# Wide attention with one pair of maximum banks, four score banks and padded maximum rows

## The chip, the cores and the metric

One core of one Trainium2 chip. The metric is the device time of one execution in microseconds, as the median of the runs shown; a profiled execution of the same program gives the span, the busy times and the trace.

## The reference

Four blocks of attention and feed-forward work on 2048 rows of 128 features, 16 heads. The change is in block 2, an attention with 16 query heads of 64 dimensions and 4 key/value heads, each shared by four query heads:

```python
q = (x @ Wq).reshape(B, L, 16, 64); k = (x @ Wk).reshape(B, L, 4, 64); v = (x @ Wv).reshape(B, L, 4, 64)
q = q * cos + _rotate_half(q) * sin; k = k * cos + _rotate_half(k) * sin
attn = jax.nn.softmax(jnp.einsum('bqkgd,bskd->bkgqs', qg, k) * 64 ** -0.5, axis=-1)
out = jnp.einsum('bkgqs,bskd->bqkgd', attn, v).reshape(B, L, 1024) @ Wo
```

## The kernel before

**Projection** (`project_wide`, L672). 40 tiles of 128x512: 8 key tiles, then 32 query tiles. For each tile PE makes two float32 products, DVE multiplies them by cosine and sine (L806, L807), POOL adds the two (L827), ACT copies the sum to float16 (the high half, L771), and DVE subtracts that from the sum (the low half, L813). A key tile holds two key heads, 64 rows each; `places` (L718) writes them to separate slots, so each half takes two instructions of 64 rows. Eight DMAs (L742) copy each key head to the other 64 rows, so that two query heads, one on rows 0 to 63 and one on rows 64 to 127, can both meet it.

**Attention** (`wide_attention`, L831) runs 256 steps: 16 units (a key head g and a chunk of 512 queries) of 16 steps. PE's order of work is written out by hand in the loop at L1022; all other engines follow with loops of their own in the same order. In loop turn p, with s = p - 19:

- `max_pair(p, 0)` and `max_pair(p, 2)` (L954): scores of 128 queries against 512 keys for four heads j, two at a time on the two halves of the rows, three float16 products each (high by high, low by high, high by low, L963). The results rotate through three PSUM banks. DVE takes the maximum over the 512 keys of each with one reduction per head (`take_max`, L1117, L1121). They run 19 turns (a unit and `LEAD` = 3) ahead of the scores.
- `score_pair(s, 0)` and `score_pair(s, 2)` (L972): the scores transposed, 128 keys by 512 queries, three products per head (L979) and a fourth (L983) that subtracts the maximum: a 2-row product of a constant and `m_rows`, which holds the two float16 halves of minus the maximum, for head j on partitions 32j and 32j + 1. The banks are a ring of three (`claim`, L969), released by ACT's exponential (L1088), which writes `probs`. Heads go in the order 0, 1, 3, 2.
- `pv(s - 2)` (L992): four float32 products of 128 rows by 64 columns (L999), accumulated over a unit.
- once per unit: `turn` (L986), a transposition of the maxima, which ACT copies (L1056) and SP spreads with two DMAs (`put_rows`, L923, L926); `sum_up` (L1003) in step 2; the reciprocal on DVE in step 5 (L1140); `scale_out` on POOL in step 7 (L1162); `y` on PE (L1017) in step 9; `add_y` on POOL in step 10 (L1169).

The softmax's denominators are summed over keys as `probs` come: DVE adds heads 0 and 1, POOL heads 2 and 3 (`add_up`, L1102, L1113), both from SBUF. DVE's order in a turn is the four maxima of p, then the two additions of step s - 1; POOL waits only for ACT's exponentials of heads 2 and 3 of step s. Step 0 of a unit is not added, and the additions of step 1 overwrite `sums`, so they wait for the products of `sum_up` of the unit before.

```python
                if 0 <= s < STEPS:
                    score_pair(s, 0)
                if p < STEPS:
                    max_pair(p, 2)
                if 0 <= s < STEPS:
                    score_pair(s, 2)
                if s >= PV_LAG:
                    pv(s - PV_LAG)
```

So a turn of PE is maximum pair 0, score pair 0, maximum pair 2, score pair 2, values. The first 19 turns have no scores (the lead; the first 16 also make the value tiles, L1030), the last 19 steps no maxima (the tail). In `narrow_attention` (L338), which is not changed, DVE takes two heads' maxima with one reduction over two banks (L627).

Of the kernel before, what the change touches and what calls it, by code (L numbers as in the profile page):

```python
# [13 lines left out]
P = 128  # L14
# [5 lines left out]
LEAD = 5  # L20
FULL = TT - LEAD
# [650 lines left out]
def project_wide(nc, psum, name, xn, mean_w, wq, wk, rope, q_hi, q_lo, k_hi, k_lo, exp_scale):  # L672
# [6 lines left out]
    with ExitStack() as ctx:  # L679
# [30 lines left out]
        low_ready = sem("low_ready")  # L710
        twin_in = sem("twin_in")
# [6 lines left out]
        def places(t, q_part, k_part):  # L718

            n, c = tiles[t]  # L720
            at = slice(c * CW, (c + 1) * CW)
            if n < QJ:
                return [(slice(0, P), q_part[:, n, at])]
            low, high = slice(0, 64), slice(64, P)
            return [(low, k_part[low, 2 * (n - QJ), at]), (high, k_part[high, 2 * (n - QJ) + 1, at])]

        def parts_through(t):

            return sum(1 if n < QJ else 2 for n, c in tiles[:max(t, 0)])

        @block.sync
        def _(sp):
# [4 lines left out]
            sp.wait_ge(high_ready, parts_through(K_TILES))  # L737
            sp.wait_ge(low_ready, parts_through(K_TILES))
            for part in (k_hi, k_lo):
                for g in range(2 * KJ):  # L740
                    own, other = (slice(0, 64), slice(64, P)) if g % 2 == 0 else (slice(64, P), slice(0, 64))
                    sp.dma_start(part[other, g, :], part[own, g, :]).then_inc(twin_in, 16)  # L742
# [20 lines left out]
        def _(act):  # L763
# [59 lines left out]
        def _(pool):  # L823
            for t in range(len(tiles)):
                pool.wait_ge(turned_done, t + 1)
                after(pool, low_ready, parts_through(t - R + 1))
                nc.gpsimd.tensor_tensor(value[:, t % R, :], by_cos[:, t % R, :], by_sin[:, t % R, :],  # L827
                                        ALU.add).then_inc(value_ready, 1)


def wide_attention(nc, psum, name, xn, x, ident16, q_hi, q_lo, k_hi, k_lo, exp_scale, wv, wo, inv_dram):  # L831
# [10 lines left out]
    M_BANKS = 3  # L842
    S_BANK, S_BANKS = 3, 3
    O_BANK = 6
    J_ORDER = (0, 1, 3, 2)
    SUM_STEP, INVERT_STEP, SCALE_STEP, Y_STEP = 2, 5, 7, 9
    with ExitStack() as ctx:
# [15 lines left out]
        m_rows = sb("m_rows", [P, 2, CW], F16)  # L863
# [29 lines left out]
        for s in range(STEPS):  # L893
            p = s + OFF
            order += [("score", s, j) for j in J_ORDER]
# [23 lines left out]
        def _(sp):  # L919
# [22 lines left out]

            put_rows(0)
# [7 lines left out]
        def _(pe):  # L951
            PRODUCTS = ((q_hi, k_hi), (q_lo, k_hi), (q_hi, k_lo))

            def max_pair(p, j0):  # L954
                g, c, i = unit_of(p)
                qt, kc = i // CH, i % CH
                for t in (0, 1):
                    after(pe, max_taken, 4 * p + j0 + t - M_BANKS + 1)
                for k, (q, key) in enumerate(PRODUCTS):
                    for t in (0, 1):  # L960
                        j = J_ORDER[j0 + t]
                        rows = slice(64 * (j % 2), 64 * (j % 2) + 64)
                        mm = nc.tensor.matmul(psum[:, (4 * p + j0 + t) % M_BANKS, :],  # L963
                                              q[rows, 2 * g + j // 2, c * CW + qt * P:c * CW + qt * P + P],
                                              key[rows, g, kc * CW:kc * CW + CW], start=k == 0, stop=k == 2)
                        if k == 2:
                            mm.then_inc(max_ready, 1)
# [4 lines left out]
            def score_pair(s, j0):  # L972
                g, c, kt = unit_of(s)
                for j in J_ORDER[j0:j0 + 2]:
                    claim(("score", s, j))
                for k, (q, key) in enumerate(PRODUCTS):
                    for j in J_ORDER[j0:j0 + 2]:
# [934 lines left out]
```

## Time and profile before

| | us |
|---|---|
| median of 3 runs (lowest, highest) | 4688.14 (4686.64, 4690.13) |
| the profiled execution: its time, its span | 4693.13, 4691.3 |
| projection of block 2 in the span | 1685 to 1780 |
| lead of wide attention | 1780 to 1856 |
| steps with maxima and scores | 1856 to 3263 |
| tail and end of wide attention | 3263 to 3385 |

Over the span PE is busy 85%, DVE 70%, ACT 58%, POOL 22%; between 1856 and 3263 us PE is busy 1354 of 1407 us, DVE 919, ACT 634 and POOL 626. Rows of a timeline are single instructions or runs of equal ones; the second number is from the first's start to the last's end, and matmul records overlap, so the time of a stage is read from start to start.

### The profile page before, as it was taken

The page shows a single profiled execution, that of the slowest core. Times are in us where ns is not written, and L with a number is a line of the kernel's source. Part 1 is how long each engine was busy: PE and PEld are TensorE (multiplying, and loading weights), DVE is VectorE, ACT ScalarE, POOL GpSimd, SP SyncE. Part 2 cuts the span into 40 slices and gives each one's busy share as a digit, 9 for nine tenths or more (in the row PEclk, how much of TensorE's full clock was granted, in tenths as well). Part 3 has the DMA queues.
Part 4 walks back from the last instruction along what each step waited for, and adds up shares of the span by engine and source line. Part 5 has one row for each costly group of instructions (what it writes and reads, how often), then busy time and mean ns, then how long its engine had stood idle before and what let it go on. Part 6 is the DMA issues. An engine that isn't in the chain of part 4 may idle for free. (4 is left out here: it accounts for less than half of the span.)

```text
span 4691.3 us, 77238 instructions
## 1 busy us (share of the span) xinstructions
PE 3973.4 (85%) x30202; PEld 1332.7 (28%) x30202; DVE 3305.4 (70%) x4169; ACT 2735.1 (58%) x4923; POOL 1045.1 (22%) x793
## 2 busy tenths in 40 slices
PE   5888894688888777999999999999789688888687
PEld 2222232222222322222222222222244222222332
DVE  5999964399999177666666666666221399999288
ACT  2999992269999522444444444444323279999455
POOL 1000000100000042444344444444412100000055
PEclk6999996779999888999999999999989789999898
DMA  2000000110000010000000000000021100000030
GB/s 61 2 4 4 5 2 4 57 16 4 2 5 5 8 47 6 6 6 6 6 10 6 6 6 6 10 6 6 10 73 36 40 10 5 5 2 5 4 80 29
DMA packets 54348, 71.38 MB, mean 15 GB/s; under 512 B 20176, under 2 KB 32096, under 8 KB 53344
## 3 DMA queue, kind: packets, MB, share of 16 engines
q1 hardware_dynamic: 54000, 66.58, 5.4%
q8 instruction: 238, 3.90, 0.3%
q14 instruction: 110, 0.90, 0.1%
HBM read 55.41 MB, written 8.00 MB: 14 GB/s over the span
## 5 line engine op out<-in xcount | busy, mean ns | idle before, releaser
L627 DVE TENSOR_REDUCE att_tile_max<-psum 128x2 f32<-128x1024 f32 x1536 | 1745.8, 1212 | 67.3 <-PE psum L489 67.2
L609 ACT ACTIVATE att_probs<-psum 128x512 f32<-128x512 f32 x3072 | 1630.5, 597 | 111.2 <-PE psum L501 75.2
L1088 ACT ACTIVATE att_probs<-psum,exp_scale 128x512 f32<-128x512 f32 x1024 | 648.4, 684 | 755.5 <-PE psum L983 710.0
L520 PE MATMUL psum<-att_probs,v_ext 128*32 128x256 f32 x12288 | 984.9, 393 | 29.2 <-ACT att_o_sb L594 29.2
L1121 DVE TENSOR_REDUCE att_tile_max<-psum 128x1 f32<-128x512 f32 x1024 | 659.3, 686 | 473.5 <-PE psum L963 473.5
L489 PE MATMUL psum<-k_all,q_all 24*128 24x512 f16 x3072 | 627.7, 405 | 210.4 <-DVE att_tile_max L627 185.0
L1113 POOL TENSOR_TENSOR att_sums<-att_sums,att_probs 128x512 f32<-128x512 f32 x448 | 569.9, 1293 | 585.3 <-ACT att_probs L1088 585.3
L501 PE MATMUL psum<-q_all,k_all 26*128 26x512 f16 x3072 | 676.5, 388 | 3.7
L999 PE MATMUL psum<-att_probs,att_v_all 128*64 128x512 f32 x2048 | 504.4, 614 | 0.0
L665 POOL TENSOR_TENSOR att_o_sb<-att_o_sb,att_inverse_all 128x512 f32<-128x512 f32 x48 | 59.5, 1272 | 1576.7 <-DMA att_inverse_all<-inv 1576.7
L489 PEld LDWEIGHTS psum<-k_all,q_all 24*128 24x128 f16 x3072 | 145.7, 91 | 892.8 <-DVE att_tile_max L627 840.8
L520 PEld LDWEIGHTS psum<-att_probs,v_ext 128*32 128x32 f32 x12288 | 244.8, 108 | 381.4 <-issue 314.2
L1113 DVE TENSOR_TENSOR att_sums<-att_sums,att_probs 128x512 f32<-128x512 f32 x448 | 313.4, 740 | 47.6 <-ACT att_probs L1088 47.6
L1602 PE MATMUL psum<-expert_in,moe_w 128*128 (+1 forms) x512 | 261.3, 616 | 0.0
L963 PE MATMUL psum<-k_hi,q_hi 64*128 64x512 f16 x1024 | 203.0, 392 | 47.3 <-DVE att_tile_max L1121 41.6
L979 PE MATMUL psum<-q_hi,k_hi 64*128 64x512 f16 x1024 | 198.9, 380 | 51.5 <-ACT att_probs L1088 26.3
L1586 PE MATMUL psum<-moe_hidden,moe_w 128*128 128x512 f32 x384 | 202.9, 612 | 33.8 <-DVE moe_gated L1655 17.9
L501 PEld LDWEIGHTS psum<-q_all,k_all 26*128 26x128 f16 x3072 | 188.2, 91 | 85.2 <-ACT att_probs L609 62.5
L983 PE MATMUL psum<-att_m_rows,att_row_unit 2*128 2x512 f16 x1024 | 200.1, 387 | 0.0
L979 PE MATMUL psum<-q_hi,k_lo 64*128 64x512 f16 x1024 | 199.8, 379 | 0.0
L979 PE MATMUL psum<-q_lo,k_hi 64*128 64x512 f16 x1024 | 199.3, 378 | 0.0
L963 PE MATMUL psum<-k_hi,q_lo 64*128 64x512 f16 x1024 | 198.6, 383 | 0.0
(328 smaller groups left out, 3254.2 us busy)
## 6 DMA issues: line engine op xcount, KB each, us to landing
moe_gate<-gates_dram SPq DMA_DIRECT2D x64, 256.0 KB, 3.2
att_inverse_all<-inv SPq DMA_DIRECT2D x64, 128.0 KB, 2.9
moe_w<-in_l_w SPq DMA_DIRECT2D x24, 256.0 KB, 6.0
k_all<-k SPq DMA_DIRECT2D x36, 96.0 KB
q_all<-q SPq DMA_DIRECT2D x36, 96.0 KB
k<-proj_parts SPq DMA_DIRECT2D x12, 256.0 KB
q<-proj_parts SPq DMA_DIRECT2D x12, 256.0 KB
att_inverse_all<-inv SPq DMA_DIRECT2D x48, 64.0 KB
```

What stands on the lines that cost most here:

```text
L489: mm = nc.tensor.matmul(psum[:, 2 * (n % 2) + j - j0, :], q_all[rows, g * S + c * CW + qt * P:g * S + c * CW + qt * P + P], k_all[rows, g ...
L501: nc.tensor.matmul(psum[:, bank(("score", s, j)), :], k_all[rows, g * S + kt * P:g * S + kt * P + P], q_all[rows, g * S + c * CW:g * S + c ...
L520: mm = nc.tensor.matmul(psum[32 * j:32 * j + 32, O_BANK, at], v_ext[:, kt, 4 * g + j, :], probs[:, 4 * (s % SLOTS) + j, at], start=kt == 0 ...
L609: nc.scalar.activation(probs[:, 4 * (s % SLOTS) + j, :], psum[:, bank(("score", s, j)), :], ACT.Exp, scale=float(8 ** -0.5) / HALF_SCALE * ...
L627: nc.vector.tensor_reduce(tile_max[:, (p // TT) % 2, j0:j0 + 2, i // CH, i % CH], psum[:, 2 * (n % 2):2 * (n % 2) + 2, :], AX.X, ALU.max). ...
L963: mm = nc.tensor.matmul(psum[:, (4 * p + j0 + t) % M_BANKS, :], q[rows, 2 * g + j // 2, c * CW + qt * P:c * CW + qt * P + P], key[rows, g, ...
L979: nc.tensor.matmul(psum[:, bank(("score", s, j)), :], key[rows, g, kt * P:kt * P + P], q[rows, 2 * g + j // 2, c * CW:c * CW + CW], start= ...
L999: mm = nc.tensor.matmul(psum[at:at + 64, O_BANK + j // 2, :], v_all[:, kt, 64 * g:64 * g + 64], probs[:, 4 * (s % SLOTS) + j, :], start=kt ...
L1088: nc.scalar.activation(probs[:, 4 * (s % SLOTS) + j, :], psum[:, bank(("score", s, j)), :], ACT.Exp, scale=exp_scale).then_inc(ring_taken, 1)
L1113: engine.tensor_tensor(sums[:, j, :], before, probs[:, 4 * (s % SLOTS) + j, :], ALU.add).then_inc(added, 1)
L1121: nc.vector.tensor_reduce(tile_max[:, (p // TT) % 2, j, i // CH, i % CH:i % CH + 1], psum[:, n % M_BANKS, :], AX.X, ALU.max).then_inc(max_ ...
L1602: nc.tensor.matmul(psum[:, k % 4, :], w1[:, e, j * P:(j + 1) * P], t[:, bass.ds(c * CW, CW)], start=True, stop=True).then_inc(h_ready, 1)
```

## The change

Both query heads of a pair now find their key head through `key_at`; a key tile is stored whole (128 rows) in slot 0 and its swapped twin in slot 1, so each half of a key tile is one instruction. POOL makes the low halves of every fourth query tile. The maximum's rows stand on 64 partitions per head, two of them filled and the others zeroed once by a POOL memset (`m_rows`, twice as large), so the fourth product has 64 rows like the others; SP spreads them with four DMAs per unit. The maxima use one pair of banks, taken by one reduction over both; the scores use a ring of four banks. In PE's order the two score pairs follow one another, between the two maximum pairs, and heads go 0, 1, 2, 3. Two constants that nothing used are dropped. The diff, cut to its core:

```diff
-        def places(t, q_part, k_part):
...
+        def place(t, q_part, k_part):
             n, c = tiles[t]
             at = slice(c * CW, (c + 1) * CW)
+            return q_part[:, n, at] if n < QJ else k_part[:, n - QJ, 0, at]
+        def pool_takes(t):
+            return t >= K_TILES and t % 4 == 3
...
-                for rows, dst in places(t, q_hi, k_hi):
-                    nc.scalar.copy(dst, value[rows, t % R, :]).then_inc(high_ready, 1)
+                nc.scalar.copy(place(t, q_hi, k_hi), value[:, t % R, :]).then_inc(high_ready, 1)
...
             def low(t):
-                for k, ((rows, high), (rows, dst)) in enumerate(zip(places(t, q_hi, k_hi), places(t, q_lo, k_lo))):
-                    dve.wait_ge(high_ready, parts_through(t) + k + 1)
-                    nc.vector.tensor_tensor(dst, value[rows, t % R, :], high, ALU.subtract).then_inc(low_ready, 1)
+                if not pool_takes(t):
+                    dve.wait_ge(high_ready, t + 1)
+                    nc.vector.tensor_tensor(place(t, q_lo, k_lo), value[:, t % R, :], place(t, q_hi, k_hi),
+                                            ALU.subtract).then_inc(low_ready, 1)
...
                 nc.gpsimd.tensor_tensor(value[:, t % R, :], by_cos[:, t % R, :], by_sin[:, t % R, :],
                                         ALU.add).then_inc(value_ready, 1)
+                if t and pool_takes(t - 1):
+                    low(t - 1)
...
-    M_BANKS = 3
-    S_BANK, S_BANKS = 3, 3
+    S_BANK, S_BANKS = 2, 4
     O_BANK = 6
-    J_ORDER = (0, 1, 3, 2)
...
-        m_rows = sb("m_rows", [P, 2, CW], F16)
+        m_rows = sb("m_rows", [P, 2, 2, CW], F16)
...
                 for part in range(2):
-                    sp.dma_start(m_rows[part:P:32, u % 2, :],
-                                 max_rows[part * 16:part * 16 + 16, u % 2, :]).then_inc(rows_in, 16)
+                    for b in range(2):
+                        sp.dma_start(m_rows[part:P:64, u % 2, b, :],
+                                     max_rows[part * 16 + 8 * b:part * 16 + 8 * b + 8, u % 2, :]).then_inc(rows_in, 16)
...
             def max_pair(p, j0):
                 g, c, i = unit_of(p)
                 qt, kc = i // CH, i % CH
-                for t in (0, 1):
-                    after(pe, max_taken, 4 * p + j0 + t - M_BANKS + 1)
+                after(pe, max_taken, 2 * p + j0 // 2)
                 for k, (q, key) in enumerate(PRODUCTS):
-                    for t in (0, 1):
-                        j = J_ORDER[j0 + t]
+                    for j in (j0, j0 + 1):
                         rows = slice(64 * (j % 2), 64 * (j % 2) + 64)
-                        mm = nc.tensor.matmul(psum[:, (4 * p + j0 + t) % M_BANKS, :],
+                        mm = nc.tensor.matmul(psum[:, j % 2, :],
...
-                for j in J_ORDER[j0:j0 + 2]:
-                    rows = slice(32 * j, 32 * j + 2)
-                    nc.tensor.matmul(psum[:, bank(("score", s, j)), :], row_unit[rows, :], m_rows[rows, s // TT % 2, :],
-                                     start=False, stop=True).then_inc(ring_ready, 1)
+                for j in (j0, j0 + 1):
+                    rows = slice(64 * (j % 2), 64 * (j % 2) + 64)
+                    nc.tensor.matmul(psum[:, bank(("score", s, j)), :], row_unit[rows, :],
+                                     m_rows[rows, s // TT % 2, j // 2, :], start=False,
+                                     stop=True).then_inc(ring_ready, 1)
...
                     score_pair(s, 0)
+                    score_pair(s, 2)
                 if p < STEPS:
                     max_pair(p, 2)
-                if 0 <= s < STEPS:
-                    score_pair(s, 2)
...
-            def take_max(p, t):
+            def take_max(p, j0):
                 i = p % TT
-                j, n = J_ORDER[t], 4 * p + t
-                dve.wait_ge(max_ready, n + 1)
-                nc.vector.tensor_reduce(tile_max[:, (p // TT) % 2, j, i // CH, i % CH:i % CH + 1],
-                                        psum[:, n % M_BANKS, :], AX.X, ALU.max).then_inc(max_taken, 1)
+                dve.wait_ge(max_ready, 2 * p + j0 // 2 + 1)
+                nc.vector.tensor_reduce(tile_max[:, (p // TT) % 2, j0:j0 + 2, i // CH, i % CH], psum[:, 0:2, :], AX.X,
+                                        ALU.max).then_inc(max_taken, 1)
...
+            nc.gpsimd.memset(m_rows[:, :, :, :], 0.0).then_inc(consts_set, 1)
```

## Rows read from the trace of the kernel before

**Rows 1.** Timeline of one step (start us, us, engine, line, operation [idle before]):

```profile
2540.13 0.39 PE L963 MATMUL psum<-k_hi,q_hi 64*128 64x512 f16 x2
...
2540.79 0.38 PE L979 MATMUL psum<-q_hi,k_hi 64*128 64x512 f16 x2
...
2541.85 0.39 PE L963 MATMUL psum<-k_hi,q_hi 64*128 64x512 f16 x2
...
2542.78 0.39 PE L979 MATMUL psum<-q_hi,k_hi 64*128 64x512 f16 x2
...
2543.54 0.39 PE L983 MATMUL psum<-att_m_rows,att_row_unit 2*128 2x512 f16 x2
...
2543.86 1.94 PE L999 MATMUL psum<-att_probs,att_v_all 128*64 128x512 f32 x8
...
2543.96 1.27 ACT L1088 ACTIVATE att_probs<-psum,exp_scale 128x512 f32<-128x512 f32 x2 [0.74 <-PE psum L983]
...
2545.31 2.49 POOL L1113 TENSOR_TENSOR att_sums<-att_sums,att_probs 128x512 f32<-128x512 f32 x2 [3.11 <-ACT att_probs L1088]
...
2545.73 0.39 PE L963 MATMUL psum<-k_hi,q_hi 64*128 64x512 f16 x2
```

**Rows 2.** The same timeline, in the step after a sum of denominators:

```profile
2532.61 0.39 PE L963 MATMUL psum<-k_hi,q_hi 64*128 64x512 f16 x2
...
2532.75 2.36 DVE L1113 TENSOR_TENSOR att_sums<-att_probs 128x512 f32<-128x512 f32 x2 [2.87 <-PE psum L1008]
2532.80 3.44 POOL L1113 TENSOR_TENSOR att_sums<-att_probs 128x512 f32<-128x512 f32 x2 [15.91 <-PE psum L1008]
...
2536.20 2.49 POOL L1113 TENSOR_TENSOR att_sums<-att_sums,att_probs 128x512 f32<-128x512 f32 x2
...
2537.91 1.93 DVE L1113 TENSOR_TENSOR att_sums<-att_sums,att_probs 128x512 f32<-128x512 f32 x2
```

**Rows 3.** The page's groups by line: the narrow attention's maximum over two banks:

```profile
L627 DVE TENSOR_REDUCE att_tile_max<-psum 128x2 f32<-128x1024 f32 x1536 | 1745.8, 1212 | 67.3 <-PE psum L489 67.2
```

**Rows 4.** Timeline of the start of wide attention and of its lead:

```profile
1779.54 0.20 POOL L1171 MEMSET att_row_unit<- 128x128 f16 x1 [2.16 <-POOLq L35]
...
1784.36 0.61 PE L963 MATMUL psum<-k_hi,q_hi 64*128 64x512 f16 x2
...
1785.86 1.29 DVE L1121 TENSOR_REDUCE att_tile_max<-psum 128x1 f32<-128x512 f32 x2 [3.21 <-PE psum L963]
...
1851.01 1.27 SPq L926 DMA_DIRECT2D att_m_rows<-att_max_rows  x2
...
1853.07 0.39 PE L963 MATMUL psum<-k_hi,q_hi 64*128 64x512 f16 x2 [0.85 <-DVE att_tile_max L1121]
...
1853.91 1.29 DVE L1121 TENSOR_REDUCE att_tile_max<-psum 128x1 f32<-128x512 f32 x2 [0.39 <-PE psum L963]
...
1854.75 0.39 PE L963 MATMUL psum<-k_hi,q_hi 64*128 64x512 f16 x2 [0.85 <-DVE att_tile_max L1121]
```

**Rows 5.** Windows (us, busy of PE, PEld, DVE, ACT, POOL; PEclk; DMA share, GB/s):

```profile
1964.00:1968.00 4.00, 4.00 (x14) 1.04 (x12) 2.35 (x3) 1.41 (x3) 2.11 (x2) 0.50 0.00 0
987.00:1000.00 13.00, 11.94 (x148) 3.44 (x144) 12.96 (x12) 12.54 (x25) 0.00 (x0) 1.00 0.00 1
940.00:986.00 46.00, 34.91 (x136) 11.17 (x135) 45.70 (x43) 11.51 (x27) 0.00 (x0) 0.50 0.27 36
```

**Rows 6.** Timeline: the output product of one unit:

```profile
2573.73 1.98 PE L1017 MATMUL psum<-att_o_sb,att_w_o 128*128 128x512 f32 x4
```

**Rows 7.** Timeline of the tail, PE: value products of two steps that follow one another:

```profile
3285.52 1.94 PE L999 MATMUL psum<-att_probs,att_v_all 128*64 128x512 f32 x8
...
3290.47 1.94 PE L999 MATMUL psum<-att_probs,att_v_all 128*64 128x512 f32 x8
```

**Rows 8.** Groups by line: the low halves of the projection:

```profile
L813 DVE TENSOR_TENSOR q_lo<-proj_value,q_hi 128x512 f16<-128x512 f32 x32 | 22.7, 709 | 0.2
...
L813 DVE TENSOR_TENSOR k_lo<-proj_value,k_hi 64x512 f16<-64x512 f32 x16 | 18.6, 1160 | 0.2
```

More of the change, by code:

```diff
@@ L19 @@
 TT = S // P
-LEAD = 5
-FULL = TT - LEAD
 QK_BOUND = 2.0 ** 10
@@ L710, in project_wide @@
         low_ready = sem("low_ready")
+        pool_low_ready = sem("pool_low_ready")
         twin_in = sem("twin_in")
@@ L716, in project_wide, with lows @@
         block = ctx.enter_context(nc.Block())
-        def places(t, q_part, k_part):
+        def place(t, q_part, k_part):
             n, c = tiles[t]
             at = slice(c * CW, (c + 1) * CW)
[L722 to L729, printed above, removed]
+            return q_part[:, n, at] if n < QJ else k_part[:, n - QJ, 0, at]
+        def pool_takes(t):
+            return t >= K_TILES and t % 4 == 3
+        def lows(t, by_pool):
+            return sum(pool_takes(k) == by_pool for k in range(max(t, 0)))
         @block.sync
@@ L736, in _ @@
             sp.dma_start(sin[:, :], rope[1]).then_inc(tables_in, 16)
-            sp.wait_ge(high_ready, parts_through(K_TILES))
-            sp.wait_ge(low_ready, parts_through(K_TILES))
+            sp.wait_ge(high_ready, K_TILES)
+            sp.wait_ge(low_ready, lows(K_TILES, False))
             for part in (k_hi, k_lo):
-                for g in range(2 * KJ):
-                    own, other = (slice(0, 64), slice(64, P)) if g % 2 == 0 else (slice(64, P), slice(0, 64))
-                    sp.dma_start(part[other, g, :], part[own, g, :]).then_inc(twin_in, 16)
+                for n in range(KJ):
+                    sp.dma_start(part[64:P, n, 1, :], part[0:64, n, 0, :]).then_inc(twin_in, 16)
+                    sp.dma_start(part[0:64, n, 1, :], part[64:P, n, 0, :]).then_inc(twin_in, 16)
             sp.wait_ge(twin_in, 16 * 4 * KJ)
@@ L894, in wide_attention @@
             p = s + OFF
-            order += [("score", s, j) for j in J_ORDER]
+            order += [("score", s, j) for j in range(4)]
             if p % TT == 1 and 2 <= p // TT <= UNITS:
@@ L952, in _, with key_at @@
             PRODUCTS = ((q_hi, k_hi), (q_lo, k_hi), (q_hi, k_lo))
+            def key_at(key, g, j, first, n):
+                rows = slice(64 * (j % 2), 64 * (j % 2) + 64)
+                return key[rows, g // 2, (g + j) % 2, first:first + n]
             def max_pair(p, j0):
@@ L993, in pv @@
                 g, c, kt = unit_of(s)
-                pe.wait_ge(ring_taken, entry["score", s, J_ORDER[3]] + 1)
+                pe.wait_ge(ring_taken, entry["score", s, 3] + 1)
                 if kt == 0:
@@ L1019, in y @@
                 mm.then_inc(ring_ready, 1)
-            pe.wait_ge(consts_set, 2)
+            pe.wait_ge(consts_set, 3)
             for p in range(STEPS + OFF + PV_LAG):
@@ L1054, in copy_rows @@
                 act.wait_ge(ring_ready, entry["turn", u, 0] + 1)
-                after(act, rows_in, 32 * (u - 1))
+                after(act, rows_in, 64 * (u - 1))
                 nc.scalar.copy(max_rows[:, u % 2, :],
@@ L1079, in _ @@
                 if s < STEPS:
-                    for j in J_ORDER:
+                    for j in range(4):
                         act.wait_ge(ring_ready, entry["score", s, j] + 1)
-                        if j == J_ORDER[0] and s >= SLOTS:
+                        if j == 0 and s >= SLOTS:
                             old = s - SLOTS
@@ L1144, in _ @@
                 if p < STEPS:
-                    for t in range(4):
-                        take_max(p, t)
+                    take_max(p, 0)
+                    take_max(p, 2)
                     if p % TT == TT - 1:
```

28 lines of the change are left out of this document (18 added, 10 removed).

## The prediction

> **What bounds the kernel now.** I read the busy shares by stage first: in the steps with scores PE is busy almost all of the time, so the stage is read from PE. Then the timeline of one step, from start to start [rows 1]: maximum pair 0.66 us, score pair with its row products 1.06, maximum pair 0.66 and then 0.27 of waiting, score pair 0.76, row products 0.32, values 1.87; in all 5.60. The wait comes from the ring of three banks: the second score pair needs a bank that the step's first exponential must leave. The three product groups of a pair take 0.66, 0.22 each, and a group of row products would be 0.22 too; but 1.06 is 0.18 more than four groups, 0.76 is 0.10 more than three, and 0.32 is 0.10 more than one. So every passage between tiles of 64 rows and tiles of another shape costs some 0.10, five of them per step. Last I read where DVE and POOL add at the same time [rows 2], since the change moves these additions against each other.
>
> **The step after the change.** PE's own work: four pairs 2.64, two groups of row products 0.44, one passage 0.10 (values after the maxima), values 1.87: 5.05. That removes 0.27 of waiting and 0.28 of passages. It would be the new step if nothing else held PE; but the second maximum pair now writes the banks of the first, so it waits until DVE has reduced those, and DVE gets to that only after its two additions of the step before.
>
> When are these done? Score row products start at 1.32 after the step's start (0.66 + 0.66), the first exponential 0.42 later (2543.54 to 2543.96) at 1.74; two take 1.27, which puts them 0.59 apart and the third's end at 3.60. POOL starts 0.08 after the exponential it needs (2545.23 to 2545.31). In the kernel before, the head it needs first is the last of the four; in the order 0 to 3 it is the third, so POOL adds from 3.68 on, for 2.49, to 6.17 [rows 1]. DVE reduces the second maximum pair from 3.27 on at the earliest and comes to its additions at about 4.4, in the middle of that. In the trace they cannot overlap: two additions of DVE that meet POOL take 2.36 and POOL's two 3.44 instead of 2.49; and DVE's pair at 2537.91, which met POOL's pair running from 2536.20 to 2538.69, ended at 2539.84, 1.15 after POOL [rows 2]. So DVE's additions end at 6.17 + 1.15 = 7.32. The reduction over two banks has a mean of 1.21, one starting every 1.14 (1745.8/1536), so it starts 0.07 before the record ahead of it ends, at 7.25, and ends at 8.46 [rows 3]. PE starts 0.16 after the reduction that it waits for (half of 1.29 + 0.07 is 0.68, and 1853.91 + 0.68 to 1854.75) [rows 4]. The second maximum pair of the next step therefore starts at 8.62, the step after that 0.66 + 0.10 + 1.87 later, at 11.25. **Two steps take 11.25, one 5.62, as against 5.60**: the gain of 0.55 on PE is a new wait in front of the second maximum pair, 0.57 a step on average. Where DVE asks while POOL's first addition still runs, the two alternate as in the first case of [rows 2], and two steps are 0.16 shorter. Its bounds: 5.05 if nothing collides; 5.8 if each of the chain's handovers costs 0.1 more. I take 5.62, as every link has its own row.
>
> **The lead**, 19 turns with maxima alone. The reductions of one pair now keep PE from the next. The trace has the lead at both clocks: early a pair's start is 1.50 ahead of DVE (1784.36 to 1785.86), late 0.84 (1853.07 to 1853.91) [rows 4]. With 1.21 + 0.16 a pair takes 2.87 or 2.21. The 37 pairs from 1784.36 to 1854.75 took 70.4; at the lower clock they take 106, +36; if the clock rises as before, after 9 of them, 9 x 2.87 + 28 x 2.21 = 88, +17. I take **+36**: the narrow attention's lead, where PE also waits for such reductions, stayed at the granted clock 0.50 (1.2 GHz) between 940 and 986 [rows 5]. POOL's new memset is 16 times the row_unit memset of 0.20 [rows 4], so 0.2 to 3.2; nothing, because the first pair may come up to 1.6 later (it starts right after the memsets; the second, at 1784.36, comes 4.5 later than it and waits for the value weights).
>
> **Steps with a duty of their own**, 14 units. (a) Step 0 of a unit has no additions and those of step 1 wait for the sum, so steps 0 to 2 have no collision: 5.05 each and 0.5 of waiting in the first, 15.65 against 16.8, -1.15. (b) After the sum, the step from 2532.61 to 2540.13 took 7.52 and the next 5.60 [rows 1, 2]. Then, the score pairs go ahead while DVE, from 0.14 on, needs 2.29 for its additions beside POOL's; reduced at 3.64, second maximum pair at 3.80 instead of 2.42, next step 0.8 of waiting: 12.3 against 13.1, -0.8. (c) The output product adds 1.9 to PE [rows 6]; PE is not waiting for DVE then, and half of it goes into the wait: -0.9. (d) scale_out and add_y are POOL's too and put one more addition's length in front of DVE about once in two units each: +0.6. (e) Turn and reciprocal: 0.2 each, of both signs. Sum -2.3 a unit, **-32**; the loss at the lower clock after some sums (0.50 from 1964 to 1968 [rows 5]) is taken as unchanged. The four row DMAs instead of two add 1.27 on SP [rows 4], between the turn in step 14 and the first score of the next unit, 8 us later; SP has nothing else due there. If that cover went, PE would wait 1.27 once per unit, 20 in all.
>
> **The tail**, 19 steps without maxima: 4.95 before [rows 7], bound by the ring; after, 0.66 + 0.22 twice, 0.10, 1.87 = 3.73, as DVE does not wait for maxima and adds before POOL. 17 x 1.22 = 21, and 2 on the steps after the sum: **-23**.
>
> **The projection.** 16 low halves of 64 rows take 18.6 of DVE, 8 of 128 rows at 0.71 take 5.7 [rows 8], and DVE sets the pace there: -13. POOL makes 8 low halves more, of about 1.25 each like its additions (2.49 for two [rows 1]): between 0, if its slack holds them, and 10, if each is paid in full; I take +3, nearer the lower end, because DVE gives up 8 operations of 0.71 in exchange. Net **-10**.
>
> Sum: +36 - 32 - 23 - 10 = -29 (the ordinary step's 0.02 would be +3 and is left out). The profiled execution took 4693.1, which is 5.0 over the median: 4664 there, **4659** as a median.
>
> **Rivals.**
> *PE sets the step.* If DVE's additions do not collide (POOL's pair over before, or additions that do overlap), the step is 5.05: 237 steps at 0.55 less, 130, of which (a) is already counted with 16: some 114 less, 4545. [Rows 2] speak against it: each meeting of the two lengthened one of them.
> *The row products stay dear.* If padding does not remove the passages (their cause being the row products and not the shape), 1.32 becomes 1.42 and PE's own step 5.3; the two-step chain grows by 0.1 to 0.2, a step by up to 0.1, so +12 to +24 over some 237 steps: 4671 to 4683, about half of which can't be told from no change. For it speaks only that no row shows a 64-row product of this kind.
> *The clock falls.* PE now waits about 0.57 in each step, 1.4 after each sum. The kernel before had such waits only after the sum, and there the clock fell in some units: from 1964 to 1968 it is 0.50 [rows 5], and a pair is 1.50 ahead of DVE instead of 0.84 [rows 4]. Four microseconds at that clock lose 2 of products. Two more such stretches per unit lose 4 to 5 each, 62 in all: 4721, slower. It decides from 15 further stretches on. Against it: between 987 and 1000 the narrow attention runs at 1.00 with DVE busy 12.96 of 13 us [rows 5], so PE waits for DVE there and keeps the clock.
> The Trainium skill has this as a rule ("TensorE: Matmul & The Clock Gate", section on a second failure mode, cycling through PSUM banks): a matmul kernel that cycles through banks idles briefly between groups often enough for the clock to swing between half and full. By that rule this rival would be the likeliest; the trace shows it after sums and not in the narrow attention.
>
> **How the numbers follow.** The forecast has 0.55, the step set by PE 0.13, dear row products 0.15, the falling clock 0.17. About 0.2%, 9.4 us, is what a measurement can tell from no change. Of the forecast's 0.55, 0.08 lies within it (lead and special steps both at their worse ends), dear row products give 0.08 within, 0.06 faster, 0.01 slower: faster 0.66, same 0.16, slower 0.18. Own range of the forecast: 4610 (steps at 5.5, the lead's better end) to 4695 (special steps worth nothing). The range reaches on to 4721 and some lower, 4590 to 4725.
>
> **What would show it.** Right: L979's row products 0.22 after their products; PE's wait before L963's second pair, released by DVE; DVE's L1113 at a mean well above 0.74 us and steps that alternate, two in 11.2; lead about 106 long; tail steps 3.7. Wrong: steps of 5.05 with DVE additions of 0.68; a lead at clock 1.00 from the middle on (20 less); PEclk below 0.9 between 1900 and 3200; two steps of over 11.5.

## The result, and the profile after

The changed kernel takes 4619.51 us (median of 4 runs, 4615.98 to 4623.62) against 4687.39 for the kernel before in the same session: 67.9 less, a ratio of 0.9854 (95% interval 0.9839 to 0.987). The forecast was 29 less, 4659, with a range that holds the result. Direction and mechanism are as forecast; the sizes are not.

The page's groups of the kernel after (busy us, mean ns, idle time before and its releaser):

```profile
L1131 DVE TENSOR_REDUCE att_tile_max<-psum 128x2 f32<-128x1024 f32 x512 | 624.2, 1219 | 328.9 <-PE psum L975 328.9
...
L1124 DVE TENSOR_TENSOR att_sums<-att_sums,att_probs 128x512 f32<-128x512 f32 x448 | 500.2, 1157 | 6.2 <-ACT att_probs L1099 6.2
...
L975 PE MATMUL psum<-k_hi,q_hi 64*128 64x512 f16 x1024 | 204.9, 397 | 139.1 <-DVE att_tile_max L1131 127.0
```

The reduction has about the 1.21 taken from [rows 3]. DVE's additions went from a mean of 740 ns to 1157, and PE now waits 127 us in front of maximum pairs for DVE, some 35 of them in the lead. The timeline of two steps that follow one another shows how:

```profile
2537.12 0.39 PE L975 MATMUL psum<-k_hi,q_hi 64*128 64x512 f16 x2
...
2540.25 0.39 PE L975 MATMUL psum<-k_hi,q_hi 64*128 64x512 f16 x2 [0.58 <-DVE att_tile_max L1131]
...
2540.76 2.50 POOL L1124 TENSOR_TENSOR att_sums<-att_sums,att_probs 128x512 f32<-128x512 f32 x2 [2.36 <-ACT att_probs L1099]
...
2541.11 1.23 DVE L1131 TENSOR_REDUCE att_tile_max<-psum 128x2 f32<-128x1024 f32 x1 [0.92 <-PE psum L975]
...
2542.25 2.15 DVE L1124 TENSOR_TENSOR att_sums<-att_sums,att_probs 128x512 f32<-128x512 f32 x2
...
2542.87 0.39 PE L975 MATMUL psum<-k_hi,q_hi 64*128 64x512 f16 x2
...
2544.17 0.38 PE L994 MATMUL psum<-att_m_rows,att_row_unit 64*128 64x512 f16 x2
2544.33 1.21 DVE L1131 TENSOR_REDUCE att_tile_max<-psum 128x2 f32<-128x1024 f32 x1
2544.39 0.38 PE L990 MATMUL psum<-q_hi,k_hi 64*128 64x512 f16 x2
...
2545.60 0.39 PE L975 MATMUL psum<-k_hi,q_hi 64*128 64x512 f16 x2 [0.18 <-DVE att_tile_max L1131]
...
2548.22 0.39 PE L975 MATMUL psum<-k_hi,q_hi 64*128 64x512 f16 x2
```

POOL adds from 2540.76 to 2543.26. DVE's pair, begun at 2542.25, ends at 2544.40, 1.14 after POOL; the reduction ends at 2545.54, and the second maximum pair starts at 2545.60. The two steps take 2548.22 - 2537.12 = 11.10. The row product lies 0.22 from its neighbours: the passages on both sides of it are gone.

After a sum of denominators the step answers to [rows 2]:

```profile
2518.71 1.06 PE L1020 MATMUL psum<-att_sums,att_ones 128*32 128x512 f32 x8
...
2519.84 2.37 DVE L1124 TENSOR_TENSOR att_sums<-att_probs 128x512 f32<-128x512 f32 x2 [1.66 <-PE psum L1020]
2519.89 3.44 POOL L1124 TENSOR_TENSOR att_sums<-att_probs 128x512 f32<-128x512 f32 x2 [16.13 <-PE psum L1020]
...
2523.40 0.39 PE L975 MATMUL psum<-k_hi,q_hi 64*128 64x512 f16 x2 [1.15 <-DVE att_tile_max L1131]
```

The meeting of DVE and POOL is the same (2.37 and 3.44), but PE waits 1.15 for it, not 1.46 as in the kernel before:

```profile
2535.86 0.39 PE L963 MATMUL psum<-k_hi,q_hi 64*128 64x512 f16 x2 [1.46 <-DVE att_tile_max L1121]
```

The windows of the lead's 37 pairs and of all units, with the granted clock behind the busy times:

```profile
1772.46:1866.67 94.21, 59.00 (x254) 15.82 (x253) 45.92 (x40) 7.49 (x18) 0.00 (x0) 0.68 0.00 0
1870.00:3300.00 1430.00, 1330.27 (x9175) 439.94 (x9171) 1109.50 (x1014) 656.04 (x1102) 738.59 (x525) 1.00 0.02 7
```

Between 1870 and 3300 the clock never leaves 1.00 (2.4 GHz). In the kernel before it fell to 0.50 (1.2 GHz) after the sum in 6 of the 14 units that have such a sum and maxima, as from 1964 on in [rows 5]. In the lead it swings; a pair from the timeline at either level, answering to [rows 4]:

```profile
1795.97 0.39 PE L975 MATMUL psum<-k_hi,q_hi 64*128 64x512 f16 x2 [1.33 <-DVE att_tile_max L1131]
...
1796.83 1.23 DVE L1131 TENSOR_REDUCE att_tile_max<-psum 128x2 f32<-128x1024 f32 x1 [0.92 <-PE psum L975]
...
1798.11 0.61 PE L975 MATMUL psum<-k_hi,q_hi 64*128 64x512 f16 x2 [0.70 <-DVE att_tile_max L1131]
...
1800.90 0.61 PE L975 MATMUL psum<-k_hi,q_hi 64*128 64x512 f16 x2 [1.32 <-DVE att_tile_max L1131]
```

A pair takes 2.14 us at 1.00 and 2.79 at 0.50. Two tail steps (for [rows 7]), then the groups of the projection's low halves (for [rows 8]):

```profile
3251.95 1.94 PE L1011 MATMUL psum<-att_probs,att_v_all 128*64 128x512 f32 x8
...
3255.65 1.94 PE L1011 MATMUL psum<-att_probs,att_v_all 128*64 128x512 f32 x8
```

```profile
L811 DVE TENSOR_TENSOR q_lo<-proj_value,q_hi 128x512 f16<-128x512 f32 x24 | 21.8, 910 | 0.0
L811 DVE TENSOR_TENSOR k_lo<-proj_value,k_hi 128x512 f16<-128x512 f32 x8 | 5.4, 679 | 0.0
...
L825 POOL TENSOR_TENSOR q_lo<-proj_value,q_hi 128x512 f16<-128x512 f32 x8 | 9.2, 1156 | 0.7 <-ACT q_hi L769 0.7
```

Where the time went in us, from the starts of instructions in the two traces (units are counted from value product to value product, and the block ends where the next one's first product starts):

| part | before | after | difference | forecast |
|---|---|---|---|---|
| projection (norm's start to first maximum pair) | 129.5 | 120.8 | -8.7 | -10 |
| lead (to the first value product) | 86.6 | 110.5 | +24 | +36 |
| units 0 to 13 | 1333.3 | 1276.6 | -56.7 | units and tail: -55 |
| units 14 and 15 to the block's end | 186.5 | 158.7 | -27.9 | |

That is 69.3 in this block. The rest of the program, in which nothing was changed, is 7 shorter in this pair of profiles; the medians differ by 67.9.

### The profile page after: what moved, and what is told of

Its sections match the earlier page's. It is cut to its first block and busy times, and to the rows that moved or that the text cites. A ratio compares the mean times of both kernels' runs of the same rounds, so it can differ in the third digit from the quotient of the medians.

```text
span 4614.7 us, 76234 instructions
## 1 busy us (share of the span) xinstructions
PE 3865.6 (84%) x30202; PEld 1343.2 (29%) x30202; DVE 3446.1 (75%) x3641; ACT 2700.8 (59%) x4915; POOL 1111.2 (24%) x802
## 5 line engine op out<-in xcount | busy, mean ns | idle before, releaser
L625 DVE TENSOR_REDUCE att_tile_max<-psum 128x2 f32<-128x1024 f32 x1536 | 1745.4, 1212 | 66.3 <-PE psum L487 66.0
L1099 ACT ACTIVATE att_probs<-psum,exp_scale 128x512 f32<-128x512 f32 x1024 | 619.5, 688 | 679.4 <-PE psum L994 631.0
L1131 DVE TENSOR_REDUCE att_tile_max<-psum 128x2 f32<-128x1024 f32 x512 | 624.2, 1219 | 328.9 <-PE psum L975 328.9
L1124 POOL TENSOR_TENSOR att_sums<-att_sums,att_probs 128x512 f32<-128x512 f32 x448 | 616.7, 1399 | 445.4 <-ACT att_probs L1099 445.3
L1124 DVE TENSOR_TENSOR att_sums<-att_sums,att_probs 128x512 f32<-128x512 f32 x448 | 500.2, 1157 | 6.2 <-ACT att_probs L1099 6.2
L1666 DVE TENSOR_TENSOR moe_gated<-psum,moe_gate 128x512 f32<-128x512 f32 x64 | 43.7, 688 | 210.1 <-PE psum L1597 198.9
L975 PE MATMUL psum<-k_lo,q_hi 64*128 64x512 f16 x1024 | 200.0, 387 | 0.0
L1011 PEld LDWEIGHTS psum<-att_probs,att_v_all 128*64 128x64 f32 x2048 | 124.3, 136 | 249.8 <-issue 155.6
```

Source lines behind the costliest of these rows:

```text
L625: nc.vector.tensor_reduce(tile_max[:, (p // TT) % 2, j0:j0 + 2, i // CH, i % CH], psum[:, 2 * (n % 2):2 * (n % 2) + 2, :], AX.X, ALU.max). ...
L975: mm = nc.tensor.matmul(psum[:, j % 2, :], q[rows, 2 * g + j // 2, c * CW + qt * P:c * CW + qt * P + P], key_at(key, g, j, kc * CW, CW), s ...
L1011: mm = nc.tensor.matmul(psum[at:at + 64, O_BANK + j // 2, :], v_all[:, kt, 64 * g:64 * g + 64], probs[:, 4 * (s % SLOTS) + j, :], start=kt ...
L1099: nc.scalar.activation(probs[:, 4 * (s % SLOTS) + j, :], psum[:, bank(("score", s, j)), :], ACT.Exp, scale=exp_scale).then_inc(ring_taken, 1)
L1124: engine.tensor_tensor(sums[:, j, :], before, probs[:, 4 * (s % SLOTS) + j, :], ALU.add).then_inc(added, 1)
L1131: nc.vector.tensor_reduce(tile_max[:, (p // TT) % 2, j0:j0 + 2, i // CH, i % CH], psum[:, 0:2, :], AX.X, ALU.max).then_inc(max_taken, 1)
```

## Experiments

Theory: in an ordinary step the second maximum pair waits because DVE's additions meet POOL's and both take longer. Rival: it waits because one pair of banks makes DVE work serially, whatever POOL does.

**POOL's additions cut to 8 columns** (in 14 of a unit's 15 additions; the rest of those sums is left out).

```diff
-            engine.tensor_tensor(sums[:, j, :], before, probs[:, 4 * (s % SLOTS) + j, :], ALU.add).then_inc(added, 1)
+            n = CW if j < 2 or kt == 1 else 8
+            engine.tensor_tensor(sums[:, j, 0:n], before[:, 0:n], probs[:, 4 * (s % SLOTS) + j, 0:n],
+                                 ALU.add).then_inc(added, 1)
```

> The kernel after the change, with POOL's additions (heads 2 and 3) cut from 512 columns to 8 in 14 of a unit's 15 (the rest of those sums is left out); order, waits and semaphores are the same. Theory, the additions of DVE collide with POOL's: DVE's pair of additions goes from about 2.15 us back to 1.37, the wait in front of the second maximum pair goes, ordinary steps take 5.00 instead of two in 11.1, a unit about 84 instead of 91.4: about 105 us less, a span of about 4510. Rival, the wait comes from the single pair of maximum banks and DVE's serial order (reduction, additions, reduction) whatever POOL does: steps stay at 5.5 and the span within 10 us of 4615.

4531.17 in one run, a span of 4529.4. A group of its page and the first maximum pair of two steps in its timeline:

```profile
L1125 DVE TENSOR_TENSOR att_sums<-att_sums,att_probs 128x512 f32<-128x512 f32 x448 | 319.7, 756 | 33.2 <-ACT att_probs L1099 33.2
```

```profile
2541.22 0.39 PE L975 MATMUL psum<-k_hi,q_hi 64*128 64x512 f16 x2
...
2546.22 0.39 PE L975 MATMUL psum<-k_hi,q_hi 64*128 64x512 f16 x2
```

DVE's mean is 756 ns, near the 740 of the kernel before, and a step takes 5.00: the rival falls. The gain is 20 short of the forecast because a unit takes 85.6, not 84: two steps per unit stay at 5.55. In front of them DVE's additions meet the full-size work that POOL kept, `scale_out` and `add_y`, and take 2.35: the collision once more, where it was not cut.

**DVE's additions between its reductions.** Nothing is left out; only the place in DVE's order changes, in all steps but those with a unit's first additions.

```diff
                     take_max(p, 0)
+                early = 1 <= s <= STEPS and s % TT != 2
+                if early:
+                    for j in (0, 1):
+                        add_up(dve, nc.vector, s - 1, j, dve_added)
                     take_max(p, 2)
...
-                if 1 <= s <= STEPS:
+                if 1 <= s <= STEPS and not early:
```

> The kernel after the change, with DVE's two additions of the step before moved from behind its second reduction to between the two reductions (except the first additions of a unit, which wait for the sum). Nothing is left out. By the collision theory POOL adds from 3.7 us after a step's start to 1.2 in the next, so DVE's pair at 1.9 to 3.3 meets nothing: 1.37 long, no wait before either maximum pair, steps of 5.00, only the two or three steps after the sum as now: 85 to 100 us less than the changed kernel, a median of 4520 to 4535. Rival, collision matters little and the second pair waits because DVE has too much to do between the pairs: additions between the reductions delay the second one even more, and the time stays or grows by up to 0.2 a step, 4620 to 4665.

4539.66, ratio 0.9674 (0.9658 to 0.969). Its timeline of one step:

```profile
2532.05 0.39 PE L975 MATMUL psum<-k_hi,q_hi 64*128 64x512 f16 x2
...
2534.06 1.28 DVE L1124 TENSOR_TENSOR att_sums<-att_sums,att_probs 128x512 f32<-128x512 f32 x2
...
2534.44 0.38 PE L975 MATMUL psum<-k_hi,q_hi 64*128 64x512 f16 x2
...
2535.70 2.50 POOL L1124 TENSOR_TENSOR att_sums<-att_sums,att_probs 128x512 f32<-128x512 f32 x2 [2.50 <-ACT att_probs L1099]
...
2537.05 0.39 PE L975 MATMUL psum<-k_hi,q_hi 64*128 64x512 f16 x2
```

DVE is done at 2535.34, before POOL begins: 1.28 and 2.50, neither lengthened, and a step of 5.00. From the first value product to the next stage 1353.6 us pass instead of 1435.2. The same work in another order gives 82 us there, and 80 in the median, where 85 to 100 was expected. Two steps per unit are not clean: DVE's additions still meet POOL's behind the sum (7.11) and its `scale_out` (5.79).

**Padding alone, and the change without it.**

```diff
 # the kernel before; ring, banks and order unchanged; m_rows, its DMAs, memset and waits as in the change
...
-                    rows = slice(32 * j, 32 * j + 2)
+                    rows = slice(64 * (j % 2), 64 * (j % 2) + 64)
```

> The kernel before the change with the padded row products alone (64 rows, four row DMAs, the memset); three maximum banks, three score banks and the order stay. Theory, passages of 0.10 us: the first exponential starts 0.10 earlier, so the second score pair's bank comes 0.10 earlier, and the second pair loses its 0.10 too: a step of 5.40 instead of 5.60, 237 steps, some 47 us less, 4640; tail steps 4.95 to about 4.75. Rival, the shape does not matter: 4687, steps of 5.60.

4636.56, ratio 0.9875 (0.9856 to 0.9893). The third score products, the row products and the values of one step in its timeline:

```profile
2558.48 0.39 PE L981 MATMUL psum<-q_hi,k_lo 64*128 64x512 f16 x2
2558.69 0.39 PE L985 MATMUL psum<-att_m_rows,att_row_unit 64*128 64x512 f16 x2
2559.02 1.94 PE L1002 MATMUL psum<-att_probs,att_v_all 128*64 128x512 f32 x8
```

Steps take 5.39 (forecast 5.40), tail steps 4.74 (4.75). Padding by itself gives 55 of the whole change's 68 us. The reverse, in the changed kernel:

```diff
 # the kernel after, with m_rows, its DMAs and waits as before the change, no memset
...
-                    rows = slice(64 * (j % 2), 64 * (j % 2) + 64)
+                    rows = slice(32 * j, 32 * j + 2)
```

> The kernel after the change with the old row products (2 rows of a 32-row tile, two row DMAs, no memset); all else stays. Theory, the passage between tiles of 64 rows and another shape costs 0.10 us: each step has three passages more than now, clean steps go from 5.00 to 5.3, and the chain through POOL's third head starts 0.3 later per two steps: two steps 11.4 instead of 11.1, some 36 us more, 4650 to 4660. Rival, the passages hide in PE's wait for DVE: two steps stay at 11.1, 0 to 10 us more. Rival, the row products cost the same in both shapes: no difference anywhere, the tail steps too (3.70).

4654.62, ratio 0.9918 (0.9902 to 0.9935), 35 more than the changed kernel by the medians, 30 by the two ratios, inside the forecast, but not by its steps. A row product and its neighbours:

```profile
2621.32 0.38 PE L988 MATMUL psum<-q_hi,k_lo 64*128 64x512 f16 x2
2621.63 0.39 PE L992 MATMUL psum<-att_m_rows,att_row_unit 2*128 2x512 f16 x2
2621.95 0.39 PE L988 MATMUL psum<-q_hi,k_hi 64*128 64x512 f16 x2
```

0.31 and 0.32 instead of 0.22. There are four such passages in a step with maxima, not three: PE's own step is 5.42 (5.00 + 4 x 0.105), the tail's, with three, 4.02. But two ordinary steps of the first unit take 11.10 to 11.21, not 11.4: most of the passages hide in the wait for DVE. From the first value product on the trace is 28 us longer: 6 in the tail and 1.6 in each unit, in the steps in which PE waits little (step 1 has 5.42 instead of 5.00). The lead with its first steps of scores is 10 longer in this trace, most of it at the clock 0.50 behind the last pair of the lead, and the projection 3.6 shorter.

**The lead on two pairs of banks.**

```diff
+        def max_bank(n):
+            return O_BANK if n < 2 * OFF and n % 2 else 0
-                after(pe, max_taken, 2 * p + j0 // 2)
+                n = 2 * p + j0 // 2
+                after(pe, max_taken, n - 1 if n < 2 * OFF else n)
...
-                        mm = nc.tensor.matmul(psum[:, j % 2, :],
+                        mm = nc.tensor.matmul(psum[:, max_bank(n) + j % 2, :],
```

> The kernel after the change, with the 38 maximum pairs of the lead alternating between banks 0, 1 and the two banks of the values (free until the first values); the units keep one pair. Theory, the lead grew because with one pair of banks PE's products and DVE's reduction of a pair take turns (2.14 us a pair at the granted clock 1.00, 2.79 at 0.50): with two pairs they overlap, a pair takes what DVE takes, 1.21, or what PE takes with the value projection at the low clock, up to 1.7: the lead goes from 110 to 55 to 70 us, the median to 4565 to 4580. Rival, the lead is set by its clock swinging or by the value projections: it stays above 100 us, within 10 of 4619.

4569.43, ratio 0.9742 (0.9727 to 0.9757). The window of its lead:

```profile
1769.35:1830.00 60.65, 52.05 (x345) 17.31 (x345) 50.73 (x46) 13.69 (x29) 2.49 (x2) 0.95 0.02 7
```

The lead takes 60.7 instead of 110.5, and the units are those of the changed kernel. With the second pair of banks DVE reduces almost without a break (50.73 of 60.65 us), and the clock is 0.95 in the mean, after its first rise 1.00. So the swinging clock was no cause of its own: it went when PE and DVE no longer took turns.

**The second maximum pair between the score pairs again.**

```diff
                     score_pair(s, 0)
-                    score_pair(s, 2)
                 if p < STEPS:
                     max_pair(p, 2)
+                if 0 <= s < STEPS:
+                    score_pair(s, 2)
```

> The kernel after the change, with the second maximum pair back between the two score pairs; four score banks, one pair of maximum banks and padded rows stay. By the collision theory the second reduction and so DVE's additions come earlier (about 1.9 us after the second maximum pair starts) and POOL's come later (2.5 after it), so they overlap by half a microsecond at most; PE then waits for the first reduction in front of the second pair instead: steps of 5.3 to 5.5 without alternation, 10 to 50 us less, 4570 to 4610. Rival, the side-by-side order is what lets the first reduction end in time: steps of 5.7 or more, over 4650.

4726.55, ratio 1.0073 (1.0058 to 1.0089): the expectation of a faster kernel is refuted, by over 100 us. Three places of its timeline, a step without additions, one with them, and the wait in step 13 of a unit:

```profile
2457.01 0.39 PE L975 MATMUL psum<-k_hi,q_hi 64*128 64x512 f16 x2
...
2457.88 1.23 DVE L1132 TENSOR_REDUCE att_tile_max<-psum 128x2 f32<-128x1024 f32 x1 [1.06 <-PE psum L975]
...
2459.16 0.39 PE L975 MATMUL psum<-k_hi,q_hi 64*128 64x512 f16 x2 [0.46 <-DVE att_tile_max L1132]
...
2462.65 0.39 PE L975 MATMUL psum<-k_hi,q_hi 64*128 64x512 f16 x2
...
2516.60 2.36 DVE L1125 TENSOR_TENSOR att_sums<-att_sums,att_probs 128x512 f32<-128x512 f32 x2
2517.08 3.00 POOL L1125 TENSOR_TENSOR att_sums<-att_sums,att_probs 128x512 f32<-128x512 f32 x2 [4.54 <-ACT att_probs L1100]
2518.08 0.39 PE L975 MATMUL psum<-k_hi,q_hi 64*128 64x512 f16 x2
...
2520.23 0.39 PE L975 MATMUL psum<-k_hi,q_hi 64*128 64x512 f16 x2 [0.46 <-DVE att_tile_max L1132]
...
2533.12 0.39 PE L975 MATMUL psum<-k_hi,q_hi 64*128 64x512 f16 x2 [2.09 <-DVE att_tile_max L1132]
```

I had let POOL meet the end of DVE's pair for half a microsecond; here POOL starts 0.48 after DVE and they share nearly all of it (2.36 and 3.00). But that meeting is not what makes the ordinary step 5.63: a step without additions takes 5.63 too (2457.01 to 2462.65), with the same wait. In both the second maximum pair comes 2.15 after the first, when the first reduction has just ended; with one score pair between the maximum pairs PE has done its work before that. So the rival holds in kind: the side-by-side order is what lets the first reduction end in time, and the wait comes from the length of that reduction, whatever POOL does. The meeting costs PE something in two steps of a unit: behind the sum, where it waits 2.00, and in step 13, which takes 8.9 and where it waits 2.08. In front of that step DVE splits the unit's maxima, one small instruction of which takes 1.20 beside POOL instead of 0.17. Stretches at the clock 0.50 follow 6 of 14 of the former waits and 13 of 14 of the latter.

**POOL's first additions of a unit behind DVE's, in the kernel before.** The question was the clock after the sum.

```diff
                 eng.wait_ge(ring_ready, entry["sum", u - 1, 0] + 1)
+                if j == 2:
+                    eng.wait_ge(dve_added, adds_through(s))
```

> The kernel before the change; POOL's first additions of a unit wait until DVE's have ended, so that the two don't meet after the sum. Question: why do the stretches at the granted clock 0.50 after the sum, 6 of 13 units before, not show after the change. Theory, PE's 1.45 us of waiting behind the sum (DVE's additions held up by POOL's) bring them: the wait shrinks to about 0.5, no stretch at 0.50 is left between 1900 and 3200, each unit is 1 us shorter by the wait and 1 by the clock, some 28 us less in all, 4660. Rival, the sum itself or the steps before it bring them: they still show in some 6 of 13 units, and only 14 us are saved, 4673. Rival, POOL's later additions hold up something else: no gain.

4716.25, ratio 1.0052 (1.0036 to 1.0067), 22 more than the kernel before: the third rival. Its timeline, and the window that follows PE's wait:

```profile
2541.19 1.27 ACT L1088 ACTIVATE att_probs<-psum,exp_scale 128x512 f32<-128x512 f32 x2 [3.44 <-POOL att_sums L1115]
2541.25 3.26 DVE L1115 TENSOR_TENSOR att_sums<-att_sums,att_probs 128x512 f32<-128x512 f32 x2
2542.02 0.61 PE L979 MATMUL psum<-q_hi,k_hi 64*128 64x512 f16 x2 [2.00 <-ACT att_probs L1088]
```

```profile
2541.50:2548.30 6.80, 6.28 (x20) 1.50 (x22) 3.01 (x2) 2.22 (x4) 4.95 (x4) 0.50 0.00 0
```

ACT may write the next probabilities only when POOL's late addition has read the old ones, and PE's wait moved from DVE to ACT and grew from 1.45 to 2.00. The wait that was to be removed was lengthened, so the run says only this of the clock: with the longer wait it falls in all 14 units, where it fell in 6 of 14.

**The parts together.** Additions between the reductions in every step, the sum one step earlier (`SUM_STEP` 2 to 1, so that the first additions of a unit find it done), two pairs in the lead.

> The changed kernel with DVE's additions between its two reductions in every step, the sum one step earlier (so that a unit's first additions never wait for it), and two pairs of maximum banks in the lead. Nothing is left out. Expected from the parts: steps of 5.00 (75 to 80 us less than after the change), 1.5 to 2 us less per unit around the sum (20 to 28), the lead 40 to 50 shorter: 4470 to 4490, some 4.5% less than before the change. If the additions meet around the sum all the same, 4500; if the lead gives nothing, 4520.

4458.84, ratio 0.9501 (0.9488 to 0.9514), below the expected range. Its units in one window:

```profile
1830.40:3120.00 1289.60, 1279.57 (x9031) 446.60 (x9031) 916.99 (x1003) 640.95 (x1079) 663.84 (x517) 1.00 0.03 8
```

PE is busy 99% of it, at 1.00. Against the changed kernel the order gave 82 and the lead 50; the remaining 32 behind the lead are put down to the earlier sum, by difference, since no run has it alone. With the old row products in this version:

> The version with additions between the reductions, the sum a step earlier and two pairs of banks in the lead, but with the old row products of 2 rows. Where PE sets the step, the passages should cost their full price: four of 0.105 us, steps of 5.42 instead of 5.00, 237 steps, tail 0.32 in 19 steps: 100 to 106 us more than with padded rows (4459), 4560 to 4565, whereas in the changed kernel, where DVE's additions beside POOL's set the step, they cost 35. Rival, the price of padding is 35 whatever sets the step: 4494.

4556.22, ratio 0.9714 (0.9698 to 0.973): 97 more, with steps of 5.42, where 100 to 106 was expected: at `scale_out`, where PE waits for DVE in both versions, the passages hide in the wait (5.60 against 5.78 with padding). Where PE sets the step, padding is worth nearly its whole price; in the changed kernel it was worth 35.

**The low halves back to DVE** (`pool_takes` returns False), in the changed kernel and in the best one.

> The kernel after the change, with the eight low halves that POOL took over in the projection given back to DVE; the whole-tile low halves and the key's layout stay. By the forecast's step on the projection (DVE sets the pace there, POOL's part costs 3 where it saves DVE 5.7) the projection, 120.8 us from the norm's start to the first maximum pair, grows by about 3 to 6. Rival, POOL's additions in the projection are late because of its low halves: it gets shorter by up to 5. Rival, the whole gain came from the tiles of 128 rows and the split does nothing: 120 to 122.

One run, 4622.7. The projection took 115.5 instead of 120.8, so the second case holds: shorter, not longer. The lead took 2.4 more.

> The version of 4459 (additions between the reductions, sum a step earlier, two pairs in the lead) with all low halves of the projection on DVE. In the changed kernel this made the projection 5.4 us shorter, but the lead behind it, whose clock swings, took 2.3 longer. Theory, POOL's low halves cost the projection what they delay POOL's own additions, and a lead that keeps its clock gives nothing back: the projection at 115 to 116 instead of 120 to 121, the lead at 60 to 61 as before, 5 us less, 4454, at the edge of what the runs can tell. Rival, what the projection gains the lead loses in any case: projection plus lead unchanged, 4459.

4454.41, ratio 0.9495 (0.9482 to 0.9508), projection 116.7 against 120.2, lead 60.5 against 60.2. The sign agrees with the theory, but the intervals of the two versions overlap, so the medians do not settle it. The traces do for the projection: from its first product to POOL's first memset behind it, which leaves out the norm and the zeroing of `m_rows`, the eight traces that leave POOL its share have 82.1 to 83.7 and these two 78.6 and 79.3. The split costs the projection 3 to 5 us.

## Why the prediction was right in kind and wrong in size

The direction and the mechanism of the step held. What failed are the sizes of three terms of the sum: the loss by the low clock after the sums, put at no change; the lead, put at +36; and the steps with a duty of their own, put at -2.3 a unit.

- **The ordinary step: right.** Two steps of the first unit take 11.09 to 11.10, forecast 11.25. POOL's start (3.64 after the step's), DVE's end 1.14 after POOL's, the reduction's 1.21 and PE's 2.62 behind the pair came as worked out; the handover from reduction to pair takes 0.06, not the 0.16 taken from the lead of single-bank reductions. The two experiments that take the meeting away, by less work for POOL and by another order for DVE, show that the wait is the meeting of the two adders. The trace also shows who pays. A DVE addition that begins while POOL's runs takes 0.72 to 1.79 us (295 of 448 do), one that begins before POOL's or alone 0.68 to 0.69; a POOL addition that begins while DVE's runs takes 1.42 to 1.80, any other 1.26 to 1.28. The rule of the Trainium skill ("SBUF — State Buffer", section "Who interferes with whom"), that a DVE instruction with two SBUF inputs contends with a GpSimd instruction that reads SBUF, and one with at most one such input, outside the 2-port modes, does not, agrees: the reduction at 2541.11, which reads PSUM, runs beside POOL and takes 1.23, where the mean of all is 1.22.
- **PE's own step: right**, 5.00 (forecast 5.05), and seen in each version with the two score pairs side by side and padded rows, in the steps in which nothing collides. **Row products: right**, 0.22. The rival of dear row products is refuted.
- **"The loss by the low clock after some sums is taken as unchanged": wrong, 14 us.** It went to nothing: the six units of 96.1 to 97.8 that the falls made before are gone, and a unit without a fall was 94.57. PE's wait after the sum and the falls behind it, run by run: 1.15, no fall in 14 units (after; the four other versions with a wait of 1.15 have none either); 1.45, 6 of 14 (before); 1.56, 4 of 14 (padding alone); 2.00, 14 of 14 (POOL's additions behind DVE's) and 6 of 14 (pairs apart). So falls came only behind the longer waits, but the length alone does not decide; what else does stays open. The forecast had worked out that the wait gets shorter and did not carry that into the clock.
- **The lead "at the lower clock", +36: wrong, 12 us.** It was +24: 37 pairs took 94.2, as much as 23 at 2.79 and 14 at 2.14, not 37 at 2.87. I took the outer bound because the narrow attention's lead stays at 0.50 [rows 5]; this one swung. The bounds (+17, +36) held it.
- **Steps with a duty of their own, -2.3: wrong, 12 us.** A unit without a fall went from 94.57 to 91.42, -3.15. Step by step in the two traces: (a) steps 0 to 2, -1.5 (forecast -1.15); (b) the two behind the sum, -1.0 (-0.8); (c) the two at the output product, -0.4 (-0.9); the other nine, in which (d) had +0.6, -0.3. So (d) is the part that failed. Steps longer than the old 5.60 are there, 5.96 where DVE meets `add_y` and 6.25 where its splitting of the maxima comes in front of the additions, a duty that the prediction had not named, but the steps behind them take 5.15 and 5.16, since what is late in one step meets less in the next.
- **Tail: right in kind**, steps of 3.70 (forecast 3.73), about 26 in all (23). **Projection: right**, -8.7 (-10). Whole-tile key halves saved DVE 13.2 (18.6 to 5.4). The split cost 3 to 5 (forecast 3), because DVE gave up 8 of 32 query halves and yet saved only 0.9 of 22.7 us: the remaining ones grew from 709 to 910 ns. POOL's memset of `m_rows` takes 1.80 and delays the first pair by 1.7, which is in the -8.7; as forecast, the second pair is not later for it (4.82 behind the first memset before, 4.88 after).
- **The falling clock (rival): refuted.** PE loses 0.55 in an ordinary step on average and is busy 1330 of 1430 us, its longest single wait is 1.38, and the clock stays at 1.00 from 1870 to 3300. What the Trainium skill tells of one kernel ("TensorE: Matmul & The Clock Gate", section on a second failure mode, cycling through PSUM banks), a clock that swings because PE idles briefly between groups, is not seen there; in the changed kernel the clock swings only in the lead of this block.

The three misses (14 + 12 + 12) and the tail's 3, less 1 in the projection, are the 40 us between -29 and the -69 of this block. They all lie on one side: the lead was taken at its dear end, (d) was added with nothing given back, and the shorter wait was not carried into the clock.

## What to carry to other kernels

When a change shortens the bounding engine's step, look at what its helpers do at the same moment: here two adders that read SBUF met in most steps, and moving two instructions of DVE between two others was worth more (80 us) than the whole change (68). Price an edit in the version where its engine sets the pace: padding was worth 97 us there, 55 in the kernel before, 35 in the changed one. Banks that lie idle in one stage can serve another use there: two more for the maxima in the lead let PE and DVE overlap instead of taking turns and gave back twice what the change had lost there. And look for the wait in a step that lacks the suspected cause: with the pairs apart, a step without additions was as long as the others.

## What the runs showed of the hardware that was not expected

- Waits of PE in most steps, 100 us in 1430 and the longest 1.38, left the granted clock at 1.00. Single waits of 1.45 to 2.08 us were followed by stretches at 0.50 in 4 to 14 of 14 units.
- Where additions of DVE and POOL meet, the one that begins later is lengthened and the one that runs keeps its time. Pairs that alternate pay on both sides: DVE 2.36 instead of 1.28, POOL 3.00 to 3.44 instead of 2.49.
- A passage between products of 64 rows and of 2 rows costs 0.10 in either direction (0.31 and 0.32 between groups instead of 0.22).
